# Two of seven products of a coupled pair of batches by a second level, and the residual added in memory

**Profiler page.** The page is one execution under the profiler, slowest core; times in us unless marked ns, Lnnn a source line. Parts: engine busy times, 40 slices in busy tenths (PEclk is TensorE's granted clock), DMA queues, the critical chain, the costliest instruction groups (busy, mean ns, idle before and its releaser), DMA issues.

```text
span 826.4 us, 13726 instructions
## 1 busy us (share of the span) xinstructions
PE 798.5 (97%) x5049; PEld 446.8 (54%) x5052; DVE 744.9 (90%) x1189; ACT 529.1 (64%) x865; POOL 87.6 (11%) x175
## 2 busy tenths in 40 slices
PE   2999989989999999999999999999999999999997
PEld 1444474535555555555555555555555555555554
DVE  7999887998998989898989898989898989898986
ACT  3988657985665656565656565656565656565650
POOL 3777571002000000000000000000000000000000
PEclk9999999999999999999999999999999999999999
DMA  9999930022214141414141414141414141414012
GB/s 348 419 420 420 428 154 1 2 78 102 103 52 153 52 153 53 153 52 153 52 153 52 153 52 153 52 153 52 154 52 153 52 153 52 153 53 153 26 77 103
DMA packets 29250, 110.53 MB, mean 134 GB/s; under 512 B 2936, under 2 KB 3328, under 8 KB 28160
## 3 DMA queue, kind: packets, MB, share of 16 engines
q1 hardware_dynamic: 29040, 109.66, 34.8%
q10 hardware_dynamic: 144, 0.00, 0.0%
HBM read 76.09 MB, written 33.56 MB: 133 GB/s over the span
## 4 chain that ended last, share of the span: by engine, by line
PE 79%; DVE 13%; ACT 3%; POOL 2%; issue 2%; DMA 1%; SPq 0%; DVEq 0%; ACTq 0%; POOLq 0%
PE ps L1579 60%; PE ps L1612 8%; DVE halves L896 4%; DVE halves L888 4%; PE ps L1552 3%; PE ps L1554 3%; PE ps L1553 3%; POOL noise L574 2%; DMA x_most<-in_x_dram 1%; ACT edges_t L756 1%; DVE mean_var L898 1%; ACT weights L744 1%; PE ps L1520 1%; ACT adj_t L737 0%; DVE inv L880 0%
## 5 line engine op out<-in xcount | busy, mean ns | idle before, releaser
L1579 PE MATMUL ps<-right,left 128*128 128x512 f16 x2316 | 515.9, 379 | 2.6 <-ACT u L731 0.7
L1579 PEld LDWEIGHTS ps<-right,left 128*128 128x128 f16 x2316 | 225.5, 98 | 256.8 <-ACT u L725 1.5
L697 ACT CAST left<-z 128x512 f16<-128x512 f32 x202 | 120.1, 617 | 136.2 <-DVE z L1087 67.5
L1130 DVE TENSOR_TENSOR left<-z,left 128x512 f16<-128x512 f32 x202 | 132.0, 685 | 0.9 <-ACT left L697 0.7
L652 ACT ACTIVATE h<-x,norms 128x1024 f32<-128x1024 f32 x62 | 76.8, 1239 | 44.9 <-DVE h_lo L1094 36.7
L1552 PE MATMUL ps<-w_hi,h_hi 128*128 128x128 f16 x496 | 86.3, 219 | 0.0
L1554 PE MATMUL ps<-w_hi,h_lo 128*128 128x128 f16 x496 | 86.3, 219 | 0.0
L1553 PE MATMUL ps<-w_lo,h_hi 128*128 128x128 f16 x496 | 86.3, 219 | 0.0
L1426 PE MATMUL ps<-x_most,ident 128*128 128x512 f32 x166 | 74.0, 606 | 11.9 <-ACT x_most L614 11.9
L1245 DVE SCALAR_TENSOR_TENSOR result<-result,bias_sb,x 128x1024 f32<-128x1024 f32 x64 | 83.1, 1299 | 0.1
L818 ACT ACTIVATE z<-ps,dinv_y 128x128 f32<-128x128 f32 x240 | 65.1, 382 | 22.7 <-PE ps L1554 22.7
(11 more groups left out here) (186 smaller groups left out, 868.6 us busy)
## 6 DMA issues: line engine op xcount, KB each, us to landing
x<-in_x_dram SPq DMA_DIRECT2D x64, 512.0 KB, 5.1
out_dram<-result SPq DMA_DIRECT2D x63, 512.0 KB, 2.9
x_most<-in_x_dram SPq DMA_DIRECT2D x27, 1024.0 KB, 18.0
x_most<-in_L_gnn_gumbel_dram SPq DMA_DIRECT2D x8, 1024.0 KB, 21.0
x_end<-in_x_dram SPq DMA_DIRECT2D x4, 1024.0 KB, 19.2
x_most<-in_x_dram SPq DMA_DIRECT2D x2, 256.0 KB, 3.0
x_most<-in_x_dram SPq DMA_DIRECT2D x1, 512.0 KB, 5.4
dinv_row<-dinv_dram SPq DMA_DIRECT2D x1, 512.0 KB, 4.2
```

Of the source, the lines that this page charges most:

```text
L697: act.copy(left[:, parity, k, 0], z[:, place_in_z(p, of)]).then_inc(left_hi_ready, 1)
L1130: dve.tensor_tensor(left[:, parity, k, 1], z[:, place_in_z(p, LEFT[k])], left[:, parity, k, 0], ALU.subtract).then_inc(left_lo_ready, 1)
L1579: mm = pe.matmul(bank(BANK[k]), left[:, p % 2, k, left_part, i * P:i * P + P], right[:, right_half, i, RIGHT[k]], start=(k in OPENS and n ...
```

**Starting point.**

| what | value |
|---|---|
| time, median of 3 runs | 829.09 us (828.97 to 829.10) |
| the profiled execution, its own time | 828.24 us |
| its span | 826.4 us |
| TensorE matmul busy | 798.5 us, 97% of the span |
| VectorE busy | 744.9 us, 90% |
| ScalarE busy | 529.1 us, 64% |
| GpSimd busy | 87.6 us, 11% |
| chain that ended last, TensorE's share | 79% |
| VectorE, adding x and bias to a result (L1245), 1,024 columns | 64 times, 1299 ns each |
| VectorE, scaling an even batch's y (L1087), 1,024 columns | 1.22 us each |
| ScalarE, making h from x (L652), 1,024 columns | 62 times, 1239 ns each |
| ScalarE, eight scalings of one batch's y (L818) | 2.17 us for the eight |
| stores of results by SyncE's queue | 63, 512 KB each, 2.9 us from issue to landing |

**Computes.**

```python
def _L0_gnn_ref(x, weight, bias, gumbel):        # x: (64, 128, 1024), weight: (128, 128)
    xp = jnp.transpose(x, (2, 0, 1))
    xs = xp;  x_avg = xs.mean(axis=1)
    x_norm = x_avg / jnp.maximum(jnp.linalg.norm(x_avg, axis=-1, keepdims=True), 1e-12)
    sim = (x_norm @ x_norm.T + 1.0) * 0.5
    sim_flat = sim.reshape(-1)
    adj = (sim_flat + gumbel[:, 0] > 1.0 - sim_flat + gumbel[:, 1]).reshape(n, n)
    adj_sym = jnp.clip(adj + adj.T, 0.0, 1.0)
    nmask = jnp.clip(adj_sym + jnp.eye(n), 0.0, 1.0)
    common = nmask @ nmask.T
    valid = adj_sym * (common > 1.0) > 0
    W = adj * jnp.where(valid, common / common.max() * common, 0.0)
    deg = W.sum(axis=0)
    dinv = jnp.where(deg > 0, deg ** (-0.5), 0.0)
    Wn = dinv[:, None] * W * dinv[None, :]       # 1024 x 1024
    xw = jnp.einsum('nbt,to->nbo', xp, weight)   # the projection
    out = jnp.einsum('sd,sbt->dbt', Wn, xw) + bias
    return jnp.transpose(out, (1, 2, 0))

h = jnp.maximum(_layernorm(x, axis=-1), 0.0)
x = x + _L0_gnn_ref(h, adj, bias, gumbel)
```

**Change tried.** In 13 of the 15 couples P3 of both pairs, which also share their right side, are taken together by a second level too (R1 to R7); five of these seven run in the first pair of the next couple or at the end of the odd pair, one pair later than P3 did. ScalarE now scales both batches' y and adds the bias to x in place; SyncE stores x with the bias to the output; VectorE's addition of x is gone, and GpSimd issues accumulating transfers which add each result to the output in memory. The last product is no longer cut into two halves of columns. Left out of the diff below are semaphores, places in memory, the plain pairs' code on ScalarE, and the functions for sums, high and low halves of the new left sides (`add_quarters_r`, `high_sums_r`, `low_sums_r`, `high_a22_r`, `low_a22_r`), which are built as those of the present second level, and `scale_c12`.

```diff
 
 COUPLED = (P1, P7, P6, P5, P3, P4)
+DEEP = (P1, P7, P6, P5, P4)
 Q1, Q2, Q3, Q4, Q5, Q6, Q7 = range(7)
 Q_ORDER = (Q1, Q2, Q6, Q7, Q5, Q4, Q3)
+R1, R2, R3, R4, R5, R6, R7 = range(7)
+R_ORDER = (R1, R6, R7, R5, R4, R3, R2)
+DEEP_COUPLES = range(1, 14)
 QS1, QS2, QS3, QS4, QA22 = range(5)
 QT1, QT2, QT3, QT4 = range(4)
 FIRST_COUPLED = 2
 A12_ODD = 8
+S4_ODD = 9
 ADDS = 5
-FIRST_LOW = 6
...
+            def store_x(b):
+                slot = b % XB
+                sp.wait_ge(x_kept_ready, b + 1)
+                sp.dma_start(out_btn[:, ds(b, 1), :], x2[slot].rearrange("p (b n) -> p b n", b=1)).then_inc(x2_in[slot], 16)
+
+            def next_load(b):
+                if b + XB < B:
+                    sp.wait_ge(x2_in[b % XB], stored_x(b))
+                    load(b + XB, b % XB)
...
+            store_x(0)
+            for b in range(1, B):
+                store_x(b)
+                next_load(b - 1)
...
+            def add_first(p):
+
+                slot = first_slot(p)
+                wait_stored(2 * p)
+                pool.wait_ge(c11_ready, p + 1)
+                pool.wait_ge(c12_ready, p + 1)
+                pool.dma_start(out_btn[:, ds(2 * p, 1), :], result[:, slot:slot + 1],
+                               accum_op=ALU.add).then_inc(result_stored[slot], 16)
...
+            add_first(PAIRS - 2)
+            add_second_half(PAIRS - 1, slice(H, N), c22_ready)
+            add_first(PAIRS - 1)
+            add_second_half(PAIRS - 1, slice(0, H), c21_ready)
...
+            def add_bias(b):
+
+                slot = b % XB
+                act.wait_ge(x2_in[slot], landed_x(b))
+                if b >= 2:
+                    act.wait_ge(h_ready, b - 1)
+                act.activation(x2[slot][:], x2[slot][:], ACT.Identity, bias=bias_sb[:, 0:1]).then_inc(x_kept_ready, 1)
...
+            act.wait_ge(bias_in, 16)
+            for b in range(3):
+                add_bias(b)
...
-            def scale_odd(b):
+            def scale_y(b):
 
                 p = b // 2
                 act.wait_ge(y_done, b + 1)
+                act.wait_ge(s_ready, 4 * p)
                 act.wait_ge(left_lo_ready, left_count(p - 1, P4, LO_ORDER))
                 for c in range(S):
-                    mul = act.activation(z[:, (A21, A22)[c // KS], c % KS * P:c % KS * P + P],
-                                         y_bank(b)[:, c * P:c * P + P], ACT.Copy, scale=dinv_y[:, c:c + 1])
+                    of = ((A11, a12_place(p)), (A21, A22))[b % 2][c // KS]
+                    mul = act.activation(z[:, of, c % KS * P:c % KS * P + P], y_bank(b)[:, c * P:c * P + P],
+                                         ACT.Copy, scale=dinv_y[:, c:c + 1])
                 mul.then_inc(y_ready, 1)
...
+            def deep_even_pair(p):
+
+                keep_u1(p)
+                add_bias(2 * p + 1)
+                add_bias(2 * p + 2)
+                high_fixed(2 * p + 3)
+                keep_u2(p)
+                scale_y(2 * p + 2)
+                high_left(p + 1, P1)
+                high_a22(p + 1)
+                keep_u4(p)
+                scale_y(2 * p + 3)
+                high_sums(p + 1)
+                high_left(p + 1, P7)
+                make_h(2 * p + 4)
+                high_left(p + 1, P5)
+                high_left(p + 1, P6)
+                high_a22_r(p + 1)
+                high_h(2 * p + 4)
+                high_left(p + 1, P4)
+                high_sums_r(p + 1)
+
+            def deep_odd_pair(p):
+
+                keep_u1(p)
+                add_bias(2 * p + 1)
+                high_fixed(2 * p + 3)
+                keep_u2(p)
+                scale_y(2 * p + 2)
+                high_left(p + 1, P1)
+                high_left(p + 1, P2)
+                keep_u4(p)
+                scale_y(2 * p + 3)
+                make_h(2 * p + 4)
+                high_left(p + 1, P7)
+                add_bias(2 * p + 2)
+                high_h(2 * p + 4)
+                high_next(p, (P5, P6, P3, P4))
...
+            def add_r1(p):
+
+                dve.wait_ge(r_done, r_count(p, R1))
+                dve.wait_ge(u4_ready, p)
+                dve.wait_ge(c11_ready, p)
+                dve.tensor_tensor(bank(BANK_B)[:, left_], u4[:, left_], F_BANK[:, left_], ALU.add).then_inc(r_added, 1)
+
+            def add_r6_r7(p):
+
+                dve.wait_ge(r_done, r_count(p, R7))
+                dve.wait_ge(u4_ready, p + 1)
+                dve.wait_ge(c11_ready, p + 1)
+                dve.tensor_tensor(u4_odd[:], u4_odd[:], F_BANK, ALU.add).then_inc(r_added, 1)
+                dve.wait_ge(r_added, ADDS * deep_before(p) + 2)
+                dve.tensor_tensor(BANK_2[:, left_], u4_odd[:, left_], F_BANK[:, right_], ALU.add).then_inc(r_added, 1)
+
+            def add_r5(p):
+
+                dve.wait_ge(r_done, r_count(p, R5))
+                dve.tensor_tensor(bank(BANK_B)[:, right_], u4[:, right_], F_BANK[:, left_],
+                                  ALU.add).then_inc(r_added, 1)
+                dve.tensor_tensor(BANK_2[:, right_], u4_odd[:, right_], F_BANK[:, left_], ALU.add).then_inc(r_added, 1)
...
-            def even_pair(p, more=True):
-
+            def even_pair(p):
+
+                rest = deep(p - 2)
+                if rest:
+                    add_r6_r7(p - 1)
+                seed_e(p)
+                low_h(2 * p + 3)
+                if rest:
+                    add_r5(p - 1)
+                add_quarters(p + 1)
+                low_left(p + 1, P1)
+                low_a22(p + 1)
+                sum_c22(p)
+                if rest:
+                    scale_c12(p - 2)
                 add_q1(p)
-                low_h(2 * p + 3)
-                seed_e(p)
-                scale_even(2 * p + 2)
-                add_quarters(p + 1)
-                sum_c22(p)
-                low_a22(p + 1)
-                low_left(p + 1, P1)
-                first_free(p)
-                scale_c(p, P3, BANK_A, first_slot(p), 1, c12_ready)
+                if not deep(p):
+                    if rest:
+                        scale_c12(p - 1)
+                    first_free(p)
+                    scale_c(p, P3, BANK_A, first_slot(p), 1, c12_ready)
                 add_left(p + 1, S3)
-                low_sums(p + 1)
                 add_left(p + 1, S1)
                 add_left(p + 1, S2)
+                low_sums(p + 1)
                 add_left(p + 1, S4)
                 low_left(p + 1, P7)
+                if deep(p):
+                    add_quarters_r(p + 1)
+                low_left(p + 1, P6)
+                if deep(p):
+                    low_h(2 * p + 4)
+                scale_c(p, P4, BANK_E, 2, 0, c21_ready)
+                low_left(p + 1, P5)
+                if deep(p):
+                    low_a22_r(p + 1)
+                    if rest:
+                        scale_c12(p - 1)
+                else:
+                    low_left(p + 1, P3)
+                low_left(p + 1, P4)
+                if p == FIRST_COUPLED:
+                    low_h(2 * p + 4)
+                    sum_right_quarters_r(QT3)
+                    sum_right_quarters_r(QT1)
+
+            def odd_pair(p):
+
+                low_h(2 * p + 3)
+                add_q6_q7(p)
+                if deep(p):
+                    low_sums_r(p)
+                seed_e(p)
+                add_q5(p)
+                sum_c22(p)
+                scale_c11(p - 1)
+                add_left(p + 1, S3)
+                if deep(p):
+                    add_r1(p)
+                low_left(p + 1, P1)
+                add_left(p + 1, S1)
+                low_left(p + 1, P2)
+                add_left(p + 1, S2)
+                if not deep(p):
+                    first_free(p)
+                    scale_c(p, P3, BANK_A, first_slot(p), 1, c12_ready)
+                low_left(p + 1, P7)
+                add_left(p + 1, S4)
                 scale_c(p, P4, BANK_E, 2, 0, c21_ready)
                 low_left(p + 1, P6)
                 low_left(p + 1, P5)
+                if deep(p):
+                    low_h(2 * p + 4)
+                scale_c11(p)
                 low_left(p + 1, P3)
                 low_left(p + 1, P4)
-                if more:
+                if not deep(p):
                     low_h(2 * p + 4)
-                add_x(1, p)
-
-            def odd_pair(p):
-
-                add_q6_q7(p)
-                low_h(2 * p + 3)
-                seed_e(p)
-                scale_even(2 * p + 2)
-                add_q5(p)
-                low_left(p + 1, P1)
-                low_left(p + 1, P2)
-                sum_c22(p)
-                scale_c11(p - 1)
-                scale_c11(p)
-                add_left(p + 1, S3)
-                add_left(p + 1, S1)
-                add_left(p + 1, S2)
-                first_free(p)
-                scale_c(p, P3, BANK_A, first_slot(p), 1, c12_ready)
-                low_left(p + 1, P7)
-                add_left(p + 1, S4)
-                low_left(p + 1, P6)
-                low_left(p + 1, P5)
```

(155 more changed lines are left out.)

216 lines of the change are left out of this document (133 added, 83 removed).

**Estimate beforehand.** The prediction took TensorE's matmul stream to bound the paired stage. From 829.1 us it took 7.8 for the second level and added 2.3 for waits and bias passes: 823.6 us, range 819.0 to 831.0.

**After the run.** Run time went up by 1.0%.

The changed kernel takes 837.28 us, median of 6 runs (836.02 to 838.66), against 829.10 us: the ratio is 1.0101, 95% interval 1.0091 to 1.0112. It is 8.2 us slower; the forecast was 5.5 us faster.

A forecast was written before the change was run, and what follows sets the result against it.

The forecast's parts named there:

- The second level: In each of 13 deep couples, two products of wide matmuls (5.18 us) give way to seven narrow (4.58): 0.60 us less, 7.8 in all.
- VectorE and ScalarE would still fit: In a deep couple of 40.4 us, VectorE would be busy about 34.5 us and ScalarE about 35.5 us.
- 0.1 us of waits: Per deep couple, as ScalarE's copies between P6 and P5 lose slack; 1.3 us in all.
- The bias passes ahead of the pairs: Three bias passes on ScalarE before the pairs, allowed 1 us.
- I let these cancel: At the end, VectorE done some 2 us earlier was set against the last transfer becoming an accumulating one from GpSimd.
- The way to the other side: ScalarE late, TensorE waiting 0.8 us per couple, end near 832 us; or slow accumulating transfers freeing slots late; slower: 0.18.

**Why the prediction was wrong.**

**The second level: right.** The forecast had TensorE's stream 0.60 us shorter in each of the 13 couples that use the second level for P3. Such a couple took 40.43 us against 41.03, and in the middle of the kernel TensorE never waited in it.

**VectorE and ScalarE would still fit: right; the waits came elsewhere.** They came to 34.6 and 34.0 us busy of 40.4, forecast as about 34.5 and 35.5. The forecast set 0.1 us of waits for each of these couples, 1.3 us in all. The first of them had 1.44 us (0.76 and 0.68, for ScalarE's copies) and the other twelve none, so the sum is near by luck. The bias passes ahead of the pairs, set at 1 us, show no such cost: the third pair starts at 208.35 us against 208.07, and in the other runs between 207.3 and 208.8.

**"I let these cancel": a step that failed.** The forecast had VectorE done some 2 us earlier at the end and set that against the slower last transfer, so that the end cost nothing. VectorE's part came true: it ended 0.7 us behind the last matmul, against 2.8 before. But the end of the span went from 5.25 us behind the last matmul to 10.87, 5.6 us longer. The last 256 KB took 6.7 us from issue to landing when added in memory by GpSimd, against 1.7 us for SyncE's last store of 128 KB, and near 2.9 us more passed before the span ended, against 0.8. With only the last two pairs added on VectorE and stored by SyncE the end was 4.6 us and the kernel took 829.8 us.

**The entry was not priced: the larger step that failed.** The forecast summed the middle and gave all waits together 2.3 us. Nothing in its sum stood for the places of `result` in the first couple of pairs, which has no second level for P3. That couple took 48.6 us against 41.0 and so lost 7.6 us. The adding transfer of the second pair landed 12.5 us after its issue; VectorE stood 5.55 us for its place in `result`, TensorE 2.08 us behind it, and then ran 3.4 us at the 1.2 GHz level, which cost 1.7 us. Waits of 0.88 and 0.17 us for ScalarE's copies stood in this couple too; without the addition all of these were gone. The transfer was late for two reasons: it was issued behind a low half of h in GpSimd's order, 0.6 us behind another one, and it adds in memory. With only GpSimd's order in the first pairs changed that pair's two transfers each landed after 5.3 us and the kernel took 832.4 us. The other part of the entry is three waits of TensorE: 1.80 us at the end of the first couple, 0.76 and 0.68 us in the next. They stand there without any adding. The 1.80 us come from VectorE's new order in the plain odd pair: with P3's bank scaled earlier there they were gone, but the 0.76 us grew to 2.14 us, and the kernel took 836.6 us.

**The way to the other side was named, in the wrong place.** The forecast named a slow accumulating transfer that frees places late, but as a cost in each couple and only as a rival. TensorE waited for no transfer in any of the 13 couples with the second level for P3. The cost lay in the first couple, in the last one (1.09 us), and behind the last matmul.

**The main cause, outright:** adding the results in memory, where places of `result` or the end of the kernel wait for the transfer. The same kernel with the same transfers from GpSimd but without the addition took 826.8 us, 10.5 us less than the 837.3 us of the change and 0.24% less than before (0.14% to 0.33%); its transfers landed after 3.5 us in the median, not 6.9. Of those 10.5 us some 5.9 lie in front of the second couple, 1.3 in the last couple and 3.4 behind the last matmul. What is then left agrees with this sum: 829.1 - 7.8 for the second level, + 3.2 for the three waits at the entry, + 2.2 for the end (7.48 us against 5.25, GpSimd's plain transfers in place of SyncE's) is 826.7 us.

Left open: how much of the longer landing is the transfer's own work and how much the traffic beside it. A transfer with no other result beside it took about 2.4 us more with the addition (5.3 us against 2.9), but SyncE's stores of x also fell from 4.6 to 2.9 us once the addition was gone. In the stretches from one milestone to the next about half a microsecond between the second couple and the last matmul isn't assigned, nor about 0.9 us in the first couple. No run put GpSimd's new order at the start and SyncE's stores at the end together; from their two gains, 4.9 and 6.3 us, the estimate is 826 us, below the kernel before.

**What to carry to other kernels.**

A transfer that adds in memory takes an addition off a busy engine, but its result place stays taken longer, here 6.9 us in place of 2.9; ask first whether that place is wanted soon, at the start, at the end, and where the order of stages changes. A saving that repeats in every stage is read well from one steady stage, but the entry and the end need a sum of their own. On an engine that works in order, put the issue of a transfer that frees a place ahead of work that waits for someone else.

**What was not expected of the hardware.**

A transfer of 512 KB from GpSimd landed after 3.5 us in the median when it wrote and 6.9 when it added, at best 5.1; two issued 0.6 us apart took 9.0 and 12.5. The Trainium skill (DMA: Bandwidth & Descriptors, "SWDGE vs HWDGE vs iDMA") says that adding during a transfer can be issued from GpSimd alone, so SyncE's shorter way was not to be had for it.

Between the landing of the last transfer and the end of the span there passed 2.9 us with an adding one (825.61 + 6.7 to 835.2), 3.9 us with a plain one from GpSimd (818.40 + 2.3 to 824.6), and 0.5 to 0.8 us when the last ones were SyncE's. What fills that time no row shows.

The low half of h on GpSimd, one instruction of 1,024 columns, took 2.13 us in the changed kernel while VectorE stood idle for most of it, and 2.66 us some 22 us later beside VectorE's work on the right sides. In that same place it took 4.64 us in the run whose VectorE also added x there. That the work beside it makes the difference is likely, but no run shows it by itself.
